# Moving one key half and one value chunk from ticks 13 and 14 to ticks 21 and 23 of a software-pipelined two-layer attention and MoE kernel

### What does this kernel compute?

```python
# per batch, layer norm ahead of every part; 16 heads of 16
q, k, v = ln(x) @ Wq0.T + bq, ctx @ Wk0.T + bk, ctx @ Wv0.T + bv
s = q k^T / 4                                  # 1600 x 361
x = x + softmax(top32(s)) v @ Wo0.T + bo
x = x + moe(ln(x))                             # 8 experts, 2 per token, hidden 352, and a shared one
q, k = rope(ln(x) @ Wq1.T), rope(ctx @ Wk1.T)
x = x + softmax(q k^T / 4) (ctx @ Wv1.T) @ Wo1.T
x = x + fp6(ln(x)) @ fp6(Wff).T + bff
```

### What does the change do?

`k0b`, the second half of the next batch's first-layer keys, moves from tick 13 to tick 21 on TensorE and ScalarE, and in bank A from ahead of the expert uses to behind them. `v1_2`, the third value chunk of the second layer, moves from tick 14 to tick 23, and in bank B from ahead of `xeT1` to behind `moe`. The wait ahead of the next batch's first two score tiles (tick 26) names `k0a` instead of `k0b`; those tiles read the first key half alone. In tick 21 `k0b` stands ahead of the last down projections (`DOWNS`), in tick 23 `v1_2` ahead of the transposes.

```diff
         plan_a += [("k1a", 1), ("v1_0", 1), ("v1_1", 1), ("cx1T", 3), ("k0a", -1), ("xn1T", 1), ("sh_up", 1), ("v0_1", -1), ("q0", -1),
-                   ("k0b", -1), ("xeT0", 1)]
-        plan_a += [(f"up{x}", 1) for x in range(len(UPS))] + [("xn2T", 1), ("q1", 1)]
-        plan_b += [("k1b", 1), ("v0_0", -1), ("cx0T", 1), ("out0", 1), ("v0_2", -1), ("out1", 3), ("gate", 1), ("xn0T", -1), ("v1_2", 1), ("xeT1", 1),
-                   ("moe", 1), ("xqT", 3), ("ff", 3)]
+                   ("xeT0", 1)]
+        plan_a += [(f"up{x}", 1) for x in range(len(UPS))] + [("k0b", -1), ("xn2T", 1), ("q1", 1)]
+        plan_b += [("k1b", 1), ("v0_0", -1), ("cx0T", 1), ("out0", 1), ("v0_2", -1), ("out1", 3), ("gate", 1), ("xn0T", -1), ("xeT1", 1),
+                   ("moe", 1), ("v1_2", 1), ("xqT", 3), ("ff", 3)]
...
                 if prep:
...
-                    if k == 13:
+                    if k == 21:
                         keys(A, PA, st, "k0b", "wk0", 1, ctxT).then_inc(A.full, 1)
...
-                    if k == 14:
-                        values(B, PB, st, "v1_2", "wv1", 2, ctxT1).then_inc(B.full, 1)
...
                 if mid:
+                    if k == 23:
+                        values(B, PB, st, "v1_2", "wv1", 2, ctxT1).then_inc(B.full, 1)
...
                             if prep:
-                                A.wait_read(pe, st, "k0b")
+                                A.wait_read(pe, st, "k0a")
                                 scores0(prep, (0, 1))
...
-                    if k == 13:
+                    if k == 21:
                         read(A, st, "k0b", [(K0[prep.par][:, 1, :], PA[:, 0:KEYS], bk0[:, 1:2])])
...
-                    if k == 14:
+                    if k == 23:
                         read_values(B, PB, st, "v1_2", V1[mid.par], 2)
```

### What did one profiled run look like?

The page is one execution under the profiler, slowest core; times in us unless marked ns, Lnnn a source line. Parts: engine busy times, 40 slices in busy tenths (PEclk is TensorE's granted clock), DMA queues, the critical chain, the costliest instruction groups (busy, mean ns, idle before and its releaser), DMA issues.

```text
span 1127.6 us, 26040 instructions
## 1 busy us (share of the span) xinstructions
PE 956.8 (85%) x8388; PEld 653.6 (58%) x8388; DVE 994.4 (88%) x3205; ACT 753.1 (67%) x1690; POOL 734.2 (65%) x1106
## 2 busy tenths in 40 slices
PE   4557798999899998999898998999898998888873
PEld 2325565666666666666666666666666666556541
DVE  2979999999999999999999999999999999994443
ACT  1554768686877768686777767686777777585631
POOL 2554674776877777776877677776876777666321
PEclk9668999999999999999999999999999999999986
DMA  6320010101010000101010000101010000000000
GB/s 208 114 78 17 15 35 15 35 16 38 15 35 18 11 30 15 39 15 39 15 35 19 17 23 14 38 15 39 15 36 18 22 18 15 22 15 22 8 2 7
DMA packets 25983, 33.84 MB, mean 30 GB/s; under 512 B 3538, under 2 KB 23290, under 8 KB 25850
## 3 DMA queue, kind: packets, MB, share of 16 engines
q1 hardware_dynamic: 25850, 32.18, 9.4%
HBM read 22.98 MB, written 1.64 MB: 22 GB/s over the span
## 4 chain that ended last, share of the span: by engine, by line
PE 45%; DVE 23%; ACT 14%; issue 11%; POOL 5%; DMA 0%; SPq 0%; ACTq 0%; DVEq 0%; POOLq 0%; another core or an unknown queue 0%
PE PA L457 14%; DVE V L1149 10%; PE PB L457 9%; DVE R L1170 8%; PE S L457 7%; PE TB L504 6%; PE S0a L457 3%; PE C L457 2%; ACT XE L894 2%; DVE nb L1079 2%; ACT E L932 2%; ACT PT L785 2%; PE S0b L457 2%; ACT E L957 2%; POOL XN L1222 2%
## 5 line engine op out<-in xcount | busy, mean ns | idle before, releaser
L1170 DVE MATCH_REPLACE8 R<-V,R 128x361 f32<-128x361 f32 (+1 forms) x624 | 318.4, 516 | 0.0
L1149 DVE MAX8 V<-R 128x8 f32<-128x361 f32 (+1 forms) x624 | 300.0, 517 | 2.9
L1253 POOL TENSOR_TENSOR WT<-E,ER 128x361 f32<-128x361 f32 (+1 forms) x208 | 198.7, 960 | 104.4 <-ACT ER L816 102.5
L785 ACT ACTIVATE PT<-TB 128x384 f32<-128x384 f32 (+1 forms) x416 | 198.4, 477 | 94.0 <-PE TB L504 93.0
L457 PE MATMUL S<-K,QB 128*128 128x361 f32 (+1 forms) x424 | 163.1, 472 | 3.8 <-POOL QB L1227 3.8
L1079 DVE TENSOR_REDUCE nb<-S 128x1 f32<-128x361 f32 (+1 forms) x196 | 101.2, 516 | 51.0 <-PE S L457 51.0
L504 PE MATMUL TB<-ident_sb,E 128*128 128x128 f32 (+1 forms) x624 | 106.0, 279 | 34.2 <-ACT E L957 26.0
L504 PE MATMUL TB<-ident_sb,WT 128*128 128x128 f32 (+1 forms) x624 | 106.1, 280 | 30.4 <-POOL WT L1253 29.4
L816 ACT ACTIVATE ER<-R,nb 128x361 f32<-128x361 f32 (+1 forms) x208 | 123.1, 595 | 2.7 <-DVE R L1170 2.7
L957 ACT ACTIVATE E<-S,nb 128x361 f32<-128x361 f32 (+1 forms) x196 | 109.7, 559 | 19.5 <-DVE nb L1079 18.3
L504 PEld LDWEIGHTS TB<-ident_sb,E 128*128 128x128 f32 (+1 forms) x624 | 68.2, 142 | 75.2 <-issue 30.9
(11 more groups left out here) (172 smaller groups left out, 2159.8 us busy)
## 6 DMA issues: line engine op xcount, KB each, us to landing
ctxT<-in_ctxT SPq DMA_DIRECT2D x32, 361.0 KB, 3.2
KS<-KP SPq DMA_DIRECT2D x32, 180.5 KB, 2.2
PT<-in_w_up SPq DMA_DIRECT2D x4, 704.0 KB, 5.7
PT<-in_w_down SPq DMA_DIRECT2D x8, 256.0 KB, 3.9
Xin<-in_x SPq DMA_DIRECT2D x16, 100.0 KB
QR<-QR SPq DMA_DIRECT2D x32, 50.0 KB, 1.9
out<-X SPq DMA_DIRECT2D x16, 100.0 KB
PT<-in_w_down SPq DMA_DIRECT2D x8, 96.0 KB, 4.2
```

The costliest lines, as they stand in the source:

```text
L785: last = nc.scalar.activation(dst, src, func if bias is None else ACT.Identity, **({} if bias is None else {"bias": bias}))
L1149: ins = nc.vector.max(out=V8[0:n, q, r, :], in_=src)
L1170: ins = nc.vector.match_replace(out=r_of(t)[0:n, :], in_to_replace=V8[0:n, q, r, :], in_values=src, imm_value=GONE)
L1253: nc.gpsimd.tensor_tensor(WT[q][0:n, 0:KEYS], E[ebuf(b, t)][0:n, :], ER[q][0:n, :], ALU.subtract).then_inc(w0_ready, 1)
```

### How long did it take before?

| | |
|---|---|
| median of 3 runs | 1132.01 us (1131.59 to 1135.59) |
| the profiled execution | 1129.8 us, span 1127.6 us |
| busy over the span | TensorE 85%, VectorE 88%, ScalarE 67%, GpSimd 65% |
| one steady step, 454.5 to 517.7 us (63.20 us) | TensorE 57.51, VectorE 60.78, ScalarE 46.17, GpSimd 46.34 us busy |
| granted TensorE clock in that step | 1.00 |
| 70 to 1000 us, granted clock 0.98 | TensorE 831.35, VectorE 892.08 us busy |
| 1000 to 1127 us, granted clock 0.88 | TensorE 91.24, VectorE 61.02 us busy |

### What was expected?

The prediction took VectorE as the bound where the change acts. Per full step +1.5 - 0.8 = +0.7 us, perhaps +0.5, made 7 to 10 us over 14 full steps: 1139 us, range 1125 to 1149 us.

### Did it help?

The kernel now needs 1.4% more time.

The changed kernel took 1147.67 us (median of 6 runs, 1144.86 to 1149.86), the kernel before 1131.59 us in the runs beside it (1130.52 to 1135.59): 1.4% slower, ratio 1.0141 with a 95% interval of 1.0116 to 1.0165. The profiled execution took 1145.77 us, with a span of 1143.6 us. The median rose by 16.1 us, where 7 to 10 us had been forecast.

What follows compares the result with a forecast made beforehand.

Steps and rivals of the forecast that it cites:

- Nothing is removed, only moved; between ticks 2 and 15 VectorE never waits, so these products were not on the path there.: Ticks 13 and 14: the two products leaving them, about 2.2 us of TensorE together, were claimed off the path.
- About 0.8 us a step come back at the experts.: Expert ticks 17 and 19: TensorE enters earlier, giving back about 0.8 of the 1.10 us VectorE waits there.
- The 2.2 us find only 0.63 us of slack, so 1.5 us delay the scores.: Ticks 21 and 23: slack ahead of tick 24's transposes absorbs 0.63 us; about 1.5 us delays scores of ticks 24 and 26.
- The stall at the expert sum is part of the same delay, not one more.: Tick 22: VectorE's add waits because the key half precedes the last down projections; claimed no cost beyond the 1.5 us.
- TensorE absorbs both, and the two expert waits vanish: 1117 us.: Strongest faster case: products absorbed at ticks 21 to 24, 1.1 us saved in each of 14 steps; chance of faster 0.2.
- The loads that wait for these products still have several ticks.: Loads waiting for the two moved products: claimed to have several ticks left before their readers; no cost given.

### Why was the prediction right about the direction and wrong about the size?

The prediction named a slower kernel, 1139 us, 7 us up; measured were 1147.67 us, 16.1 us up. The range (1125 to 1149 us) holds the median, though three of the six runs lie just above it; the size is off by more than a factor of two, because one cost was put at nothing: what it does to TensorE's clock to empty ticks 13 and 14.

**The main cause.** The loss has two parts. About 7 us come from order: in their new place the products delay the scores, 0.51 us in each of some 14 full steps. The other 9 us go away when the emptied place is filled again: with an unread copy of the value product put into tick 14 the changed kernel took 1138.73 us although it computed more, no steady step lost clock, and the steady steps kept their 63.65 us. In the steady steps the price of the emptied place is TensorE's clock. TensorE is idle for 1.38 us in a row there, waiting for ScalarE, and behind that gap the granted clock falls in some of the steps, from 2.4 to 1.2 GHz for about 3 us, which lengthens the step by 0.7 to 1.3 us. Three traces of kernels with this gap have 18 such dips between 160 and 960 us; tick 14's transposes, which end the gap, start 34.2 us into an undisturbed step, and all 18 dips start 34.1 to 35.0 us into theirs.

How the 9 us divide is shown only in part. In the profiled execution of the change two slowed steps cost 2.5 us. With the change made in 12 of the steps alone, the profiled execution had nine, about 10 us. The rest lies in the first steps and at the end, where the clock is not the only cause (see below).

**"Nothing is removed, only moved; between ticks 2 and 15 VectorE never waits, so these products were not on the path there."** VectorE does not wait there, but here the prediction went wrong: from work that was off the path it concluded that to take it away costs nothing. The two products had filled TensorE's wait for ScalarE. In the 3.50 us ahead of tick 14's transposes TensorE was busy 3.20 us before and 1.78 us after:

```profile
485.75:489.25 3.50, 3.20 (x38) 1.72 (x36) 3.50 (x13) 3.50 (x9) 3.50 (x7) 1.00 0.02 5
```

```profile
490.18:493.68 3.50, 1.78 (x32) 0.86 (x30) 3.50 (x14) 3.40 (x9) 3.35 (x7) 1.00 0.02 7
```

The first line is the kernel before, the second the changed one. The Trainium skill, page "TensorE: Matmul & The Clock Gate", section "A second HAM failure mode: psum-queue depth-cycling", describes a kernel in which short idle times between groups of matmuls let the clock swing between its two levels. The traces here agree in that the dips come right behind an idle time of 1.38 us. The dips are not in every step, and why not is not shown: the profiled execution of the change has 2, that with the key half put behind the last down projections 7, that with the change in 12 steps alone 9. The times of the change fall into two groups as well: three runs took about 1145 us at a mean clock of 0.953, three about 1149.7 us at 0.942 to 0.949.

**"About 0.8 us a step come back at the experts."** It was 0.50 us: the two late products added without taking the early ones away cost 1.01 us a step, the change 0.51. The reason given was wrong too. TensorE does not reach the expert ticks earlier for having less to do; it waits for ScalarE already at tick 14. What came earlier is ScalarE, which in the kernel before had read the key half ahead of its four expert scalings (the first two lines; the third is the exponential that tick 14's transposes wait for):

```profile
486.14 0.56 ACT L785 ACTIVATE K<-PA,bk_sb 128x361 f32<-128x361 f32 x1
486.60 1.69 ACT L894 ACTIVATE XE<-XN,gates 100x256 bf16<-100x256 f32 x4
...
488.57 0.56 ACT L957 ACTIVATE E<-S,nb 128x361 f32<-128x361 f32 x1
```

In the changed kernel the read is gone from this place:

```profile
491.04 1.70 ACT L894 ACTIVATE XE<-XN,gates 100x256 bf16<-100x256 f32 x4
...
493.01 0.57 ACT L957 ACTIVATE E<-S,nb 128x361 f32<-128x361 f32 x1
```

Counted from the step's first key product (454.52 and 459.49 us), the scalings start 0.53 us earlier, the exponential 0.53 and tick 14's transposes 0.51 us earlier, which is the whole gain. With the value chunk moved alone, where that read stays, the steady steps kept their 63.13 us: no gain.

**"The 2.2 us find only 0.63 us of slack, so 1.5 us delay the scores."** They found about 1.05 us of slack. The two products hold TensorE 2.08 us from start to next start (1.22 and 0.86), and two short waits were overlooked that the trace of before does not mark as waits. Ahead of tick 23's transposes TensorE stood for 0.23 us, which shows only in the distance of the starts (0.84 us from the scores to the transposes, where the next operation can follow after 0.61):

```profile
507.76 0.77 PE L457 MATMUL S<-K,QB 128*128 128x361 f32 x2
508.60 0.52 PE L504 MATMUL TB<-ident_sb,WT 128*128 128x128 f32 x3
```

These 0.23 us, 0.70 at tick 24 and 0.1 at tick 26 take the cost down to the measured 1.01 us. The two errors, 0.3 us too much given back and 0.5 us too much paid, nearly cancel, so it is in part luck that the sum for a step came close: +0.7 us forecast, +0.51 measured.

**"The stall at the expert sum is part of the same delay, not one more."** Right. It reads 8.8 us in 13 waits, but with the key half moved behind the last down projections that wait was gone and the kernel took 1146.66 us, with steady steps of 63.64 us.

**"TensorE absorbs both, and the two expert waits vanish: 1117 us."** Of the two only the one of 0.40 us vanished; that of 0.70 us stayed at 0.69.

**"The loads that wait for these products still have several ticks."** Right: in either trace TensorE waits for a context load once, at the start of the run (8.4 us, and 8.2 before).

**The end.** The prediction had no term for the steps without first-layer attention. There the change lost 3.6 us: 0.7 us for the chunk at tick 23, which nothing absorbs, up to the read of the queries; 1.2 us more from that read to GpSimd's first use of the swapped queries (4.18 against 3.03 us); and 1.7 us in the stretch in which TensorE stayed at half clock longer behind the wait that follows. The changed kernel there:

```profile
1088.82 1.57 PE L457 MATMUL S<-K,QB 128*128 128x361 f32 x2 [4.90 <-POOL QB L1227]
```

```profile
1092.00:1096.00 4.00, 3.37 (x12) 2.42 (x12) 1.22 (x3) 1.43 (x5) 0.00 (x0) 0.50 0.00 0
1096.00:1100.00 4.00, 4.00 (x10) 2.75 (x11) 1.57 (x4) 0.49 (x2) 0.65 (x2) 0.50 0.00 0
```

The kernel before waited 3.76 us there and was back at full clock some 7 us after its first scores, the changed one some 12 us. From the last step's second key product to the end it took 101.8 us before and 105.4 with the change; with the old order in the first and last steps it took 102.0 us, and with the gap of tick 14 filled 102.5.

The longer swap has a cause of its own. The swap, by which the rotary positions get the halves of the queries exchanged, is a DMA transfer within SBUF. The list of DMA queues and issues of the changed kernel, 1081 to 1084.5 us, has one packet of 16 KB in a queue of the kind "instruction" (queue, packets, MB, share) beside the two halves of the swap (size, median us to landing):

```profile
q8 instruction: 1, 0.02, 1.8%
QR<-QR SPq DMA_DIRECT2D x2, 50.0 KB, 2.7
```

In the kernel before, 1068 to 1070.6 us, that packet is missing and the swap lands sooner:

```profile
QR<-QR SPq DMA_DIRECT2D x2, 50.0 KB, 2.1
```

It is so for all 128 swaps in the eight traces: from its first packet to its last the swap takes 0.92 to 1.31 us in the 80 cases where no such packet runs beside it, and 1.54 to 2.48 us in the 48 where one does. At the end of the run one does in the three traces that have the chunk at tick 23 and the gap unfilled (the change, the value chunk alone, the key half behind the down projections), and in none of the other five. A steady step is not longer for it: the changed kernel's swap at 460 us takes 1.68 us beside such a packet, and the step that begins there has its 63.64 us. At the end TensorE waits for the swap. So most of these 1.2 us, and a part not known of the 1.7 us behind them, come from an instruction packet that meets this swap and not from the idle time at tick 14; no run was made to move that packet alone. Of the 2.7 us up to step 3, the part that the change causes stays open: the clock is at its lower level in parts of that stretch in every trace, and the traces differ there by up to 4.8 us from kernel to kernel.

### What carries over to other kernels?

Before work is taken out of a stretch where it is "free", ask what the engine does instead: if it fills a wait of TensorE, its absence may cost granted clock, and that price appears in no wait of the profile. Judge such a move by three rows, the length of one undisturbed step, the granted clock in stretches of a few microseconds, and the idle time in front of the stretch that slowed down. And a new wait is not yet a new cost: the 8.8 us for the expert sum were the same delay under another name.

### What did the runs show of the hardware that was not expected?

- Behind one idle time of 1.38 us, in a step where TensorE is busy 57.4 of 63.6 us, the granted clock fell in some steps and not in others: 2 steps in one execution of the change, 9 in one of a kernel with the same gap. With 0.34 us of idle time in the same place (the filled gap, and the key half moved alone) no steady step showed it. With 1.34 us (the value chunk moved alone) none did in the one profiled execution, at a mean clock of 0.961, but the three other runs had 0.945 to 0.955.
- The spread of the times does not tell the gap: the six runs of the change lie within 5.0 us and the four with the key half behind the down projections within 8.3 us, but thirteen of the kernel before lie within 5.3 us and ten with the key half alone within 5.6 us.
- A packet of 16 KB in a DMA queue of the kind "instruction" that runs beside a transfer within SBUF of 50 KB in two halves goes with a later landing: 1.54 to 2.48 us from the transfer's first packet to its last, against 0.92 to 1.31 us without one, in 48 and 80 transfers.
- Adding an unread product of 0.86 us to every step of the changed kernel made it some 9 us faster (1138.73 against 1147.67 us; 1.0060 and 1.0141 times the kernel before).
